# Pair tiles of softmax row sums joined by accumulating DMAs before their ones-matmuls

## The diff under test

Inside a group, two pair tiles are joined: after GpSimd has added pair `b`, it issues a DMA that adds pair tile `a` into pair tile `b`, SBUF to SBUF, 1 MB. TensorE multiplies only tile `b` with ones, at the key tile that `SUMS_AT` names. Groups 0 and 1 join all eight pairs into four, group 2 joins three couples, group 3 one couple. A pair buffer that was read by a DMA is free when that DMA has completed. The last sums of groups 0 and 1 stand at key tile 6 of the next group (they stood at key tile 2), the copy of the denominators at 7 instead of 3, the reciprocals at 10 instead of 6, and the scaling of the outputs at key tile 1 of the group after. SyncE's chain is split in two parts that stand between the key loads of the next group.

```diff
--- before.py
+++ after.py
@@ -131,7 +131,6 @@
 HEADS = range(HG)
 
 LAST_PAIRS = (0, 2, 4, 5)
-LAST_PAIR_AT = {0: 4, 2: 8, 4: 12, 5: 16}
 FIRST_DIRECT = 2
 
 
@@ -152,14 +151,18 @@
 
 
 
-def sum_units(s):
-
-    return [(p, p % 2 == 1) for p in range(PAIRS)]
-
-
-
-SUMS_AT = {p: 2 * p + 4 for p in range(PAIRS)}
-DEN_AT, RECIP_AT, NORM_AT = 3, 6, 10
+
+ALL_JOINED = {0: 1, 2: 3, 4: 5, 6: 7}
+JOINED = (ALL_JOINED, ALL_JOINED, {0: 1, 2: 3, 4: 5}, {0: 2})
+
+SUMS_AT = ({1: 10, 3: 14, 5: 18, 7: 22}, {1: 10, 3: 14, 5: 18, 7: 22}, {1: 10, 3: 14, 6: 16, 5: 18, 7: 18}, {2: 14, 4: 12, 5: 16})
+
+DEN_AT, RECIP_AT, NORM_AT = (7, 7, 3), (10, 10, 6), ((2, 1), (3, 1), (3, 10))
+
+
+def sums_before(s):
+
+    return sum(len(SUMS_AT[a]) for a in range(s))
 
 
 def pair_slot(s, p):
@@ -169,7 +172,7 @@
 
 def all_summed(s):
 
-    return QUADS * (s + 1) if s < LAST else QUADS * LAST + 1
+    return sums_before(s + 1) if s < LAST else sums_before(LAST) + 1
 
 
 def overlay(nc, ctx, name, *layouts):
@@ -304,7 +307,7 @@
 
         mx_full, mx_free, m16_done = sem("mx_full"), sem("mx_free"), sem("m16_done")
         s_full, exp_done, values_done, sums_done = sem("s_full"), sem("exp_done"), sem("values_done"), sem("sums_done")
-        pool_pairs = sem("pool_pairs")
+        pool_pairs, pairs_joined = sem("pool_pairs"), [sem(f"pairs_joined{n}") for n in range(len(ALL_JOINED))]
         o_copied, den_copied, rec_done, norm_done = sem("o_copied"), sem("den_copied"), sem("rec_done"), sem("norm_done")
         den_spread, rec_stored, rec_loaded, den_turned, rec_spread, rec_turned = sem("den_spread"), sem("rec_stored"), sem("rec_loaded"), sem("den_turned"), sem("rec_spread"), sem("rec_turned")
 
@@ -350,11 +353,20 @@
             before = sum(paired(a, b) for a in range(NG) for b in range(PAIRS) if (a, b) < (s, p))
             return pool_pairs, HG * before + j + 1
 
+        def joined(s, p):
+
+            n = list(JOINED[s].values()).index(p)
+            return pairs_joined[n], 16 * sum(len(JOINED[a]) > n for a in range(s + 1))
+
         def add_pair(engine, s, p, j):
 
-            n = PAIRS * s + pair_slot(s, p) if s == LAST else PAIRS * s + p
-            if j == 0 and n >= 4:
-                engine.wait_ge(sums_done, (n - 4) // 2 + 1)
+            if j == 0:
+                n = pair_slot(s, p) if s == LAST else p
+                a, b = (s, n - 4) if n >= 4 else (s - 1, n + 4)
+                if a >= 0 and b in JOINED[a]:
+                    engine.wait_ge(*joined(a, JOINED[a][b]))
+                elif a >= 0:
+                    engine.wait_ge(sums_done, sums_before(a) + list(SUMS_AT[a]).index(b) + 1)
             engine.wait_ge(exp_done, HG * (NKT * s + 2 * p + 1) + j + 1)
             engine.tensor_tensor(pair[pair_slot(s, p)][:, j, :], prob[2 * p % RING][:, j, :], prob[(2 * p + 1) % RING][:, j, :],
                                  ALU.add).then_inc(pool_pairs, 1)
@@ -418,10 +430,13 @@
                 sp.dma_start(qs[s % 3][STACK:STACK + 1, :, :].bitcast(F32).rearrange("o j (q p) -> o (j q) p", p=P),
                              mrow[:, :].bitcast(F32)).then_inc(m_loaded[s], 16)
 
-            def invert(s):
+            def spread(s):
 
                 sp.wait_ge(den_copied, s + 1)
                 sp.dma_start(den_flat[:, :], rec[0:P:HD, :].rearrange("j (r q) -> j r q", r=HD)).then_inc(den_spread, 16)
+
+            def return_inverse(s):
+
                 sp.wait_ge(rec_done, s + 1)
                 sp.dma_start(rec_dram[:, :].rearrange("j (r q) -> (j r) q", r=HD), rec_flat[:, :]).then_inc(rec_stored, 16)
                 sp.wait_ge(rec_stored, 16 * (s + 1))
@@ -479,16 +494,19 @@
             sp.wait_ge(ones_set, 32)
             sp.dma_start(ks[1][STACK:STACK + 1, :, :].bitcast(F32), ks[0][STACK:STACK + 1, :, :].bitcast(F32)).then_inc(ones_copied, 16)
             for s in range(2):
-                if s >= 1:
-                    invert(s - 1)
                 for c in range(NCH):
+                    if s >= 1 and c == 1:
+                        spread(s - 1)
+                    if s >= 1 and c == 2:
+                        return_inverse(s - 1)
                     if c == NCH - 1:
                         store_max(s + 1)
                     sp.wait_ge(s_full, HG * (NKT * s + TT * (c + 1)))
                     load_k(s + 2, c)
                 if s == 0:
                     load_q(3)
-            invert(1)
+            spread(1)
+            return_inverse(1)
             store_max(3)
 
             sp.wait_ge(s_full, HG * NKT * LAST)
@@ -503,7 +521,8 @@
                 sp.dma_start(w2_raw[n][:, :, :], ins["fc2_w"].rearrange("(f p) n -> p f n", p=P)[:, 4 * n:4 * n + 4, :]).then_inc(w2_loaded[n], 16)
 
             load_w1(0)
-            invert(2)
+            spread(2)
+            return_inverse(2)
             sp.wait_ge(s_full, HG * NKT * NG)
             load_w2(0)
             sp.wait_ge(values_done, NKT * NG)
@@ -541,6 +560,10 @@
                     if paired(s, p):
                         for j in range(HG):
                             add_pair(pool, s, p, j)
+                        for a, b in JOINED[s].items():
+                            if b == p:
+                                pool.wait_ge(*pair_added(s, p, HG - 1))
+                                nc.gpsimd.dma_start(pair[pair_slot(s, b)][:, :, :], pair[pair_slot(s, a)][:, :, :], accum_op=ALU.add).then_inc(joined(s, b)[0], 16)
 
             for k in range(TT):
                 rstds(NKT + k, k)
@@ -744,15 +767,19 @@
                                             start=(kt == 0), stop=(kt == NKT - 1))
                 last.then_inc(values_done, 1)
 
-            def key_sums(s, p, ends):
-
-                if p == 0 and s >= 1:
+            def key_sums(s, p):
+
+                first, final = list(SUMS_AT[s])[0], list(SUMS_AT[s])[-1]
+                if s < LAST and p == first and s >= 1:
                     pe.wait_ge(den_copied, s)
-                pe.wait_ge(*pair_added(s, p, HG - 1))
+                if p in JOINED[s].values():
+                    pe.wait_ge(*joined(s, p))
+                else:
+                    pe.wait_ge(*pair_added(s, p, HG - 1))
                 for j in range(HG):
                     last = nc.tensor.matmul(den_ps[j * HD:(j + 1) * HD, :], ones[:, :], pair[pair_slot(s, p)][:, j, :],
-                                            start=(s < LAST and p == 0), stop=(s < LAST and (p, ends) == sum_units(s)[-1]))
-                if ends:
+                                            start=(s < LAST and p == first), stop=(s < LAST and p == final))
+                if s < LAST:
                     last.then_inc(sums_done, 1)
 
             def direct_sums(kt):
@@ -783,13 +810,13 @@
                         values_last(n)
                     elif n >= 0:
                         values(s, n)
-                for p in range(PAIRS):
-                    if s < LAST and SUMS_AT[p] == kt:
-                        key_sums(s, p, p % 2 == 1)
-                    if s >= 1 and SUMS_AT[p] == NKT + kt:
-                        key_sums(s - 1, p, p % 2 == 1)
-                    if s == LAST and p in LAST_PAIRS and LAST_PAIR_AT[p] == kt:
-                        key_sums(s, p, False)
+                if s >= 1:
+                    for p in SUMS_AT[s - 1]:
+                        if SUMS_AT[s - 1][p] == NKT + kt:
+                            key_sums(s - 1, p)
+                for p in SUMS_AT[s]:
+                    if SUMS_AT[s][p] == kt:
+                        key_sums(s, p)
 
             def proj(k, g):
 
@@ -855,7 +882,7 @@
                 last.then_inc(xm_turned, 1)
 
             values_last(NKT - 2)
-            key_sums(LAST, LAST_PAIRS[-1], False)
+            key_sums(LAST, LAST_PAIRS[-1])
             values_last(NKT - 1)
 
             def fc1(f, half=None):
@@ -1035,7 +1062,7 @@
                         exponential(s, kt, j)
                         if kt == LAG - 1 and j == 1 and s >= 1:
                             copy_outputs(s - 1)
-                        if kt == DEN_AT and j == 1 and s >= 1:
+                        if s >= 1 and kt == DEN_AT[s - 1] and j == 1:
                             copy_denominators(s - 1)
             copy_outputs(LAST)
             def upper_a(k):
@@ -1299,12 +1326,13 @@
                     for m in maxima_in_step(s, kt):
                         maximum(*m)
                     if s >= 1:
-                        if kt == RECIP_AT:
+                        if kt == RECIP_AT[s - 1]:
                             reciprocals(s - 1)
-                        if kt == NORM_AT:
-                            dve.wait_ge(rec_loaded, 16 * s)
-                            dve.wait_ge(o_copied, s)
-                            nc.vector.tensor_tensor(aT[:, s - 1, :], aT[:, s - 1, :], rec[:, :], ALU.mult).then_inc(norm_done, 1)
+                    for g in range(LAST):
+                        if (s, kt) == NORM_AT[g]:
+                            dve.wait_ge(rec_loaded, 16 * (g + 1))
```

(2 more changed lines are left out.)

## The program it belongs to

```python
ssg = jax.nn.silu(c) @ ada_w + ada_b
msa_shift, msa_scale, msa_gate, mlp_shift, mlp_scale, mlp_gate = jnp.split(ssg, 6, axis=-1)
h = modulate(_layernorm(x, ln1_w, ln1_b), msa_shift, msa_scale)
qkv = h @ qkv_w + qkv_b
...
scores = jnp.einsum('bhqd,bhkd->bhqk', q, k) / jnp.sqrt(jnp.float32(HD))
attn = jax.nn.softmax(scores, axis=-1)
a = jnp.einsum('bhqk,bhkd->bhqd', attn, v)
...
a = a @ proj_w + proj_b
x = x + msa_gate[:, None, :] * a
h = modulate(_layernorm(x, ln2_w, ln2_b), mlp_shift, mlp_scale)
h = jax.nn.gelu(h @ fc1_w + fc1_b, approximate=True)
h = h @ fc2_w + fc2_b
x = x + mlp_gate[:, None, :] * h
```

## Where the time went without the edit

| | before |
|---|---|
| median of 3 runs | 486.71 us (486.2 to 541.99) |
| profiled execution | 487.6 us, span 485.8 us |
| TensorE busy | 473.6 us, 97% |
| VectorE busy | 310.6 us, 64% |
| ScalarE busy | 216.6 us, 45% |
| GpSimd busy | 160.0 us, 33% |
| matmuls on pair tiles | 29.3 us, 224 instructions |
| chain that ended last | TensorE 91%, VectorE 4%, ScalarE 3% |

### Profiler output for the unedited kernel

The page is one execution under the profiler, slowest core; times in us unless marked ns, Lnnn a source line. Parts: engine busy times, 40 slices in busy tenths (PEclk is TensorE's granted clock), DMA queues, the critical chain, the costliest instruction groups (busy, mean ns, idle before and its releaser), DMA issues.

```text
span 485.8 us, 6767 instructions; the slowest of 8 cores (482.9 to 485.8 us)
## 1 busy us (share of the span) xinstructions
PE 473.6 (97%) x2534; PEld 307.7 (63%) x2534; DVE 310.6 (64%) x533; ACT 216.6 (45%) x386; POOL 160.0 (33%) x140
## 2 busy tenths in 40 slices
PE   8999999999999999999999999999999979999997
PEld 8777887787687545544544444543443779888885
DVE  5665568688667978657666867746940775735453
ACT  2535323223211656547555556656785284414210
POOL 1100000000000487667667577668771100000000
PEclk9899999999999999999999999998999989999999
DMA  7946989943143933232062300008001890000002
GB/s 221 321 157 196 286 282 258 277 149 113 27 156 79 196 67 66 65 73 61 2 151 67 65 2 17 8 1 279 27 1 60 232 317 22 0 1 0 0 2 86
DMA packets 26744, 53.31 MB, mean 110 GB/s; under 512 B 3336, under 2 KB 3400, under 8 KB 26712
## 3 DMA queue, kind: packets, MB, share of 16 engines
q1 hardware_dynamic: 26712, 52.88, 38.1%
HBM read 40.93 MB, written 11.03 MB: 107 GB/s over the span
## 4 chain that ended last, share of the span: by engine, by line
PE 91%; DVE 4%; ACT 3%; issue 1%; DMA 0%; POOL 0%; ACTq 0%; POOLq 0%
PE bank L632 19%; PE bank L743 12%; PE bank L590 12%; PE bank L734 11%; PE bank L873 9%; PE bank L887 9%; PE bank L753 5%; DVE mpart L1144 3%; PE bank L673 2%; PE bank L798 2%; PE bank L573 2%; PE bank L554 2%; PE bank L763 2%; ACT prob L1014 2%; PE bank L693 1%
## 5 line engine op out<-in xcount | busy, mean ns | idle before, releaser
L1144 DVE TENSOR_REDUCE mpart<-bank 128x1 f32<-128x512 f32 x256 | 160.6, 683 | 63.7 <-PE bank L590 63.3
L359 POOL TENSOR_TENSOR pair<-prob 128x512 f32<-128x512 f32 x112 | 146.9, 1341 | 101.3 <-ACT prob L1014 101.2
L1014 ACT ACTIVATE prob<-bank 128x512 f32<-128x512 f32 x256 | 132.6, 613 | 78.5 <-PE bank L734 78.1
L590 PE MATMUL bank<-ks,qs 96*128 96x512 f32 x256 | 107.9, 428 | 1.8 <-DVE mpart L1144 0.9
L734 PE MATMUL bank<-qs,ks 97*128 97x512 f32 x256 | 92.4, 408 | 1.6 <-ACT prob L1014 1.1
L590 PEld LDWEIGHTS bank<-ks,qs 96*128 96x128 f32 x256 | 47.7, 188 | 48.5 <-issue 21.9
L743 PE MATMUL bank<-prob,vs 128*32 128x512 f32 x512 | 63.8, 611 | 0.0
L734 PEld LDWEIGHTS bank<-qs,ks 97*128 97x128 f32 x256 | 47.6, 189 | 23.2 <-ACT prob L1014 12.6
L534 POOL TENSOR_TENSOR rstd<-var_eps,minus_half 128x1 f32<-128x1 f32 x20 | 12.3, 615 | 130.1 <-DVE var_eps L1093 130.1
L990 ACT ACTIVATE st<-bank,qkv_b 128x512 fp32r<-128x512 f32 x20 | 13.6, 688 | 44.8 <-PE bank L632 42.8
L743 PEld LDWEIGHTS bank<-prob,vs 128*32 128x32 f32 x512 | 13.9, 110 | 29.9 <-issue 16.3
(11 more groups left out here) (140 smaller groups left out, 612.8 us busy)
## 6 DMA issues: line engine op xcount, KB each, us to landing
ks<-k_dram SPq DMA_DIRECT2D x45, 256.0 KB, 5.2
w_raw<-in_fc_w SPq DMA_DIRECT2D x8, 1024.0 KB, 13.0
k_dram<-st SPq DMA_DIRECT2D x15, 512.0 KB, 3.4
ada<-in_ada_w SPq DMA_DIRECT2D x6, 1024.0 KB, 10.3
x_in<-in_x SPq DMA_DIRECT2D x8, 512.0 KB, 9.7
qs<-q_dram SPq DMA_DIRECT2D x12, 256.0 KB, 7.0
q_dram<-st SPq DMA_DIRECT2D x4, 512.0 KB, 4.7
wk_raw<-in_qkv_w SPq DMA_DIRECT2D x2, 512.0 KB, 11.1
```

The source lines that it names most:

```text
L359: engine.tensor_tensor(pair[pair_slot(s, p)][:, j, :], prob[2 * p % RING][:, j, :], prob[(2 * p + 1) % RING][:, j, :], ALU.add).then_inc(p ...
L590: nc.tensor.matmul(mx_ps[n % NBANK][:, :], qs[s % 3][0:STACK, j, q * P:(q + 1) * P], ks[s % 2][0:STACK, j, c * CH:(c + 1) * CH], start=Tru ...
L1014: nc.scalar.activation(prob[kt % RING][:, j, :], score_bank(HG * n + j)[:, :], ACT.Exp, scale=SCALE).then_inc(exp_done, 1)
L1144: nc.vector.tensor_reduce(mpart[:, jq, c:c + 1], mx_ps[n % NBANK][:, :], AX_X, ALU.max).then_inc(mx_free, 1)
```

## On the chip

The edit saved 0.84% of the run time.

The changed kernel took 0.9916 of the time of the kernel before, 95% interval [0.9893, 0.9939]: 0.8% or 4.1 us faster, where 478 us had been forecast from 486.7 us. Its undisturbed runs lie between 482.69 and 484.24 us; the other three (492.84, 522.6 and 534.2 us) had a die at a lower clock and are left out of the ratio, as are such runs of the kernel before. The profiled execution took 483.12 us, with a span of 481.2 us on its slowest core, core 3.

What follows compares the result with a forecast made beforehand. TensorE was taken to bound attention, busy 47.10 us of a 48 us stretch. From 486.7 us, 11.6 us of skipped sums came off and 3 us of losses went on: 478 us, between 473.5 and 488.

Steps and rivals of the forecast that it cites:

- The gain in TensorE's queue: In attention, 12 joined pair tiles no longer multiplied by TensorE, 0.97 us each, were to save 11.6 us.
- The losses: In attention, VectorE stalls and occasional waits for joined sums were to give back 3 us of the saving.
- stalls from VectorE at 87% load: In periods without sums, VectorE's 5.5 us of reductions would let some stalls through three banks of buffering, costing 1 to 2 us.
- an occasional late sum: TensorE sometimes waiting for a joined pair tile whose transfer has not landed, put at about 1 us more.
- a period of two key tiles without sums: In attention, a period of 7.26 us was to become about 6.3 us where no sums are left.
- GpSimd's issue: GpSimd, adding 5.0 us a period, also issues a transfer every second period; it fits if the issue costs under 2 us.
- a slack of 13 to 14 us: A joined pair has about four key tiles, 13 to 14 us, from its add to its matmuls; the transfer may need 8 to 12.
- SyncE's split and the moved scaling: Splitting SyncE's chain and moving the scaling of the outputs was claimed neutral for the time.
- the ways to a longer time that the forecast named: Accumulating transfer over 20 us or holding GpSimd: 12 joins losing 2 us each, ending at 502 us; slower had chance 0.20.

## Looking back

### Why the prediction was wrong in size

The changed kernel was forecast at 478 us, 1.8% faster, and came out 0.8% faster, about 483 us.

- **The gain in TensorE's queue** was put at 12 pair tiles x 0.97 us = 11.6 us. With the 12 transfers left out and the sums still skipped the kernel took 476.08 us, ratio 0.9778, so the gain is 10.8 us. That step held, if a little large.
- **The losses** were put at 3 us: 1 to 2 us of stalls from VectorE at 87% load, and 1 us for an occasional late sum. The stalls did not show as a loss of their own: a period of two key tiles without sums took 5.99 us where 6.3 had been expected, and the difference of 11.6 to 10.8 us leaves at most 1 us for them. GpSimd's issue, allowed 2 us, took 0.89 us. The joins, estimated at 8 to 12 us with a slack of 13 to 14 us, took 7.0 to 13.4 us, and TensorE waited for no sum. What was lost to the transfers all the same is (0.9916 - 0.9778) x 487 = 6.7 us.
- **The step that failed** is the one on who waits. The forecast asked only who waits for the 1 MB transfer itself, and called SyncE's split and the moved scaling neutral. It didn't ask which other transfer the 1 MB keeps waiting; that cost stood in the sum at nothing.
- **The main cause of the missing 6.7 us** is a transfer of 8 KB. At the end of each group SyncE sends the row of maxima into the next group's queries, and TensorE starts nothing of that group before it has landed. It landed in 1.8 us before. With the join of pairs 4 and 5 under way it took 5.3 us at the end of group 1 and 3.7 us at the end of group 2 on the slowest core, and TensorE stood for 1.4 and 2.1 us. Behind the first of these gaps the granted clock averaged 0.76 over 14 us, at most 3.4 us lost. With just these two joins taken out, and two more pair tiles on TensorE, the row landed in 1.8 us again, the clock behind the first boundary was 1.00 on every core, and the kernel took 478.15 us, ratio 0.9825 [0.9805, 0.9844]. That is what the kernel without transfers and two sums more would take (478.0 us), so the other ten joins cost nothing that can be measured.
- **The clock's part varies from core to core.** In one execution of the changed kernel waits of 0.8 and 0.9 us left the clock at 1.00 on two cores, one of 1.0 us was followed by 0.76 on a third, and a core with no wait listed kept 1.00. The three cores at 1.00 took 54.1 to 54.9 us from this row to the next, the worst two 58.3 us. Why the shorter gaps go either way stays open.
- **The schedule's part.** With no join at all the new schedule took 0.9984 of the time before, and the row landed in 1.8 us: alone it is harmless. With ten joins under the old schedule the ratio was 0.987, and the row at the end of group 2 landed in 1.8 us behind a join of 7.0 us; in the changed kernel, where SyncE's loading back of the inverted denominators precedes the join by 3.9 us, the join took 9.3 us. That this load is what lengthens the join was not tried alone. At the end of group 1 the row took 4.1 to 5.3 us on all eight cores of the changed kernel and 1.8 to 4.9 us under the old schedule. So the two together make the loss.

The measured 483 us lies between the 473.5 and 488 us that were given, but by none of the ways to a longer time that the forecast named: no transfer took over 20 us, and GpSimd was not held.

That the DMA engines are shared could have been read beforehand: the Trainium skill, page "DMA: Bandwidth & Descriptors", section "Issuing engines are not separate DMA queues", states that transfers issued by different engines run on the same 16 DMA engines and interleave there. The trace agrees in its sum: SyncE's 8 KB took 5.3 us instead of 1.8 behind GpSimd's 1 MB. How the packets of the two take turns within an engine wasn't tried. At the end of group 2 the row landed 0.1 to 0.3 us behind the join on every core (323.2 and 323.0 us on the slowest), at the end of group 1 between 0.2 us behind it and 2.2 us before it; the rule behind it stays open.

At the end of group 2 the slowest core hides a part of the cost. In the 14 us from the sending of the last row the clock averaged 0.88 on the slowest core of the kernel before as on that of the changed one, so the longer wait alone shows there (1.6 us). Six of eight cores before had 1.00 in that stretch, and none in the changed kernel; their median lost 3.1 us.

### What to carry to other kernels

When work is moved from a full engine to the DMA engines, don't only compare the new transfer's time with its own slack. List the small transfers that an engine waits for while it is under way, and keep the large one out of the few microseconds ahead of them: here dropping 2 of 12 joins brought back 4.4 us. Count a gap in TensorE's queue with the clock behind it: here 1.4 us of waiting cost 4.4 us, and 0.8 us on another core cost 0.9 us. And compare all cores of one execution: they run the same program with gaps of different length, and the slowest one of the kernel before may already carry a loss that the others don't have.

### What was unexpected of the hardware

An 8 KB transfer took up to 5.3 us behind one of 1 MB from another issuer, 2.9 times its 1.8 us. One gap of 1.4 us was followed by 6.7 us at half clock, a gap of 0.9 us on another core by none. The DMA engines' load does not decide it: their mean busy share over the 14 us was 0.89 in the first case and 0.77 in the second, and with the joins under the old schedule the clock fell to 0.76 at a share of 0.34. The 1 MB SBUF-to-SBUF accumulating transfer landed in 7.0 us when undisturbed, and in 15.3 us at worst seen (joins under the old schedule, issued at 242.8 us among the key loads), where GpSimd then waited 1.6 us for it. The issue held GpSimd for 0.89 us.
